# A graph layer on one core: the last step cut to one range of 384 nodes

## What was changed

The last step (number 65, counted from 0) covers one window, nodes 99616 to 99999, in place of four. For it there is one load and one store of 384 rows, 2 gathers in place of 7, statistics of 3 node tiles (2 instructions in place of 6) and of 2 far tiles (1 in place of 4), two hit tiles, one window of h, z, product and output. The store waits for the stores of step 64, as the first one of the last step did. In the prologue GpSimd has four small operations more and one VectorE operation more goes into the flag that tells whether the table could hold all edges; the body of the loop over steps 3 to 62 is the same. The diff without those prologue tests:

```diff
@@ -74,7 +75,9 @@
 
     STEP = GROUP * WINDOW
     STEPS = -(-N // STEP)
-    BACK = STEPS * STEP - N
+    REST = N - WINDOW
+    BACK = ((STEPS - 1) * STEP - REST, (STEPS - 1) * STEP + PAIR - (N - PAIR))
+    assert 0 < N - (STEPS - 1) * STEP <= WINDOW
     PAIRS = STEPS * PAIRS_STEP
     BLOCKS = PAIRS // TABLE_ROWS
...
@@ -357,17 +364,21 @@
             broken = edges_broken(sp)
             with sp.Fori(1, STEPS // RING - 1) as it:
                 body(it, False)
-            for s in range(STEPS - RING, STEPS + 1):
+            for s in range(STEPS - RING, STEPS):
                 for half in range(2):
                     sp.wait_ge(y_ready, s * 2 - 1 + half)
-                    if s == STEPS and half == 0:
-
-                        sp.wait_ge(stored[(s - 2) % RING], 32 * ((s - 2) // RING + 1))
-                    if s + 2 < STEPS:
+                    if s + 2 < STEPS - 1:
                         load(s + 2, (s + 2) % RING, half)
+                    elif s + 2 == STEPS - 1 and half == 0:
+                        sp.dma_start(x_in[:, RING - 1, 0], rest(x)).then_inc(x_loaded[RING - 1][0], 16)
                     store(s - 1, (s - 1) % RING, half)
-            for r in range(RING):
+            sp.wait_ge(y_ready, STEPS * 2 - 1)
+
+            sp.wait_ge(stored[RING - 2], 32 * (STEPS // RING))
+            sp.dma_start(rest(out), y[:, RING - 1, 0]).then_inc(stored[RING - 1], 16)
+            for r in range(RING - 1):
                 sp.wait_ge(stored[r], 32 * (STEPS // RING))
+            sp.wait_ge(stored[RING - 1], 32 * (STEPS // RING) - 16)
 
             with sp.If(broken != 0):
...
+            link(pool.tensor_scalar(late[:, :], base[:, :], float(PAIRS - 2), float(-BACK[0]), ALU.is_ge, ALU.mult))
+            link(pool.tensor_scalar(later_still[:, :], base[:, :], float(PAIRS - 1), float(BACK[0] - BACK[1]), ALU.is_ge,
                                     ALU.mult))
+            link(pool.tensor_scalar(whole[:, :], base[:, :], float(PAIRS - 2), None, ALU.is_lt))
             pool.wait_ge(p_chain, C)
             link(pool.tensor_scalar(base[:, :], base[:, :], float(PAIR), None, ALU.mult))
             pool.wait_ge(p_chain, C)
             link(pool.tensor_tensor(base[:, :], base[:, :], late[:, :], ALU.add))
+            pool.wait_ge(p_chain, C)
+            link(pool.tensor_tensor(base[:, :], base[:, :], later_still[:, :], ALU.add))
             pool.wait_ge(p_chain, C)
             pool.tensor_scalar(base_less[:, :], base[:, :], -0.5, None, ALU.add).then_inc(c_pool, 1)
...
@@ -512,7 +530,7 @@
                 if s >= RING:
 
                     pool.wait_ge(h_ready, (s - RING + 1) * GROUP)
-                for t in range(GS):
+                for t in range(GS if s < STEPS - 1 else SHORT_SLOTS):
                     pool.indirect_dma_start(out=x_far[:, r, t, :], out_offset=None, in_=x,
                                             in_offset=bass.IndirectOffsetOnAxis(ap=src_table[:, s, t:t + 1], axis=0)
                                             ).then_inc(gathered[r], 16)
...
-            def own_statistics(it, r):
+            def own_statistics(it, r, tiles=GT):
 
                 rows = x_in[:, r].rearrange("p w (t d) -> p d (w t)", d=D)
-                for k in range(0, GT, 2):
+                for k in range(0, tiles, 2):
                     if k * 2 % GT == 0:
                         dve.wait_ge(x_loaded[r][k * 2 // GT], it * 16 + 16)
-                    last = dve.bn_stats(stats[:, r, k:k + 2, :].rearrange("p k c -> p (k c)"), rows[:, :, k:k + 2])
+                    last = dve.bn_stats(stats[:, r, k:k + 2, :].rearrange("p k c -> p (k c)"), 
+                                        rows[:, :, k:k + 2] if k + 1 < tiles
+                                        else rows[:, :, k:k + 1].to_broadcast([P, D, 2]))
                 return last
...
@@ -818,11 +842,11 @@
 
 
 
-            def far_statistics(it, r):
-                dve.wait_ge(gathered[r], it * (16 * GS) + 16 * GS)
+            def far_statistics(it, r, slots=GS):
+                dve.wait_ge(gathered[r], it * (16 * GS) + 16 * slots)
                 rows = x_far[:, r].rearrange("p k d -> p d k")
-                for k in range(0, GS, 2):
-                    pair = rows[:, :, k:k + 2] if k + 1 < GS else rows[:, :, k:k + 1].to_broadcast([P, D, 2])
+                for k in range(0, slots, 2):
+                    pair = rows[:, :, k:k + 2] if k + 1 < slots else rows[:, :, k:k + 1].to_broadcast([P, D, 2])
                     last = dve.bn_stats(stats[:, r, GT + k:GT + k + 2, :].rearrange("p k c -> p (k c)"), pair)
...
@@ -851,18 +875,19 @@
                 M = ps[:, 4 + w0:4 + w0 + GROUP // 2, 0:TILES * A].rearrange("p w (t a) -> p w t a", t=TILES)
                 return s, w0, M
 
-            def degrees(it, r, half):
+            def degrees(it, r, half, short=False):
                 s, w0, M = half_of(it, r, half)
-                dve.wait_ge(m_ready, s * GROUP + w0 + GROUP // 2)
-                dve.reciprocal(recip[:, half], M[:, :, :, D]).then_inc(f_chain, 1)
-
-            def finish(it, r, half):
+                n = 1 if short else GROUP // 2
+                dve.wait_ge(m_ready, s * GROUP + w0 + n)
+                dve.reciprocal(recip[:, half, 0:n], M[:, 0:n, :, D]).then_inc(f_chain, 1)
+
+            def finish(it, r, half, short=False):
                 s, w0, M = half_of(it, r, half)
                 if half == 0 and not (isinstance(s, int) and s < RING):
 
                     dve.wait_ge(stored[r], it * 32)
                 dve.wait_ge(f_chain, s * 2 + half + 1)
-                for w in range(GROUP // 2):
+                for w in range(1 if short else GROUP // 2):
                     for t in range(TILES):
                         last = dve.scalar_tensor_tensor(
                             out=y[:, r, w0 + w, t * D:t * D + D], in0=M[:, w, t, 0:D],
@@ -884,34 +909,36 @@
                     after = (it, r + 1) if r < RING - 1 else (it + 1, 0)
                     old = r > 0 or not first
                     new = r < RING - 1 or not last
+                    short = last and r == RING - 1
+                    full = new and not (last and r == RING - 2)
                     if new:
                         targets(*after)
-                        own_statistics(*after)
-                        far_statistics(*after).then_inc(stats_ready, 1)
+                        own_statistics(*after, GT if full else TILES)
+                        far_statistics(*after, GS if full else SHORT_SLOTS).then_inc(stats_ready, 1)
                     if old:
                         degrees(*before, 1)
                     if new:
                         hits(*after, 0)
                     if old:
                         finish(*before, 1)
-                    copy_zT(it, r, first and r == 0)
-                    if new:
+                    if not short:
+                        copy_zT(it, r, first and r == 0)
+                    if full:
                         hits(*after, 1)
                     if new:
                         inverse(*after)
-                        early_hits(after[1], 2)
+                        if full:
+                            early_hits(after[1], 2)
                         shift(*after)
+                    if full:
                         late_hits(after[1], 2)
-                    degrees(it, r, 0)
-                    if new:
+                    degrees(it, r, 0, short)
+                    if full:
                         early_hits(after[1], 3)
-                    if new:
                         late_hits(after[1], 3)
-                    finish(it, r, 0)
+                    finish(it, r, 0, short)
 
             broken = iterations(dve, body, lambda: edges_broken(dve))
-            degrees(STEPS // RING - 1, RING - 1, 1)
-            finish(STEPS // RING - 1, RING - 1, 1)
 
             with dve.If(broken != 0):
...
-                    for w in range(GROUP):
+                    for w in range(1 if last and r == RING - 1 else GROUP):
...
             broken = iterations(act, body, lambda: edges_broken(act))
-            copy_zT(STEPS - 1, GROUP - 1, False)
+            copy_zT(STEPS - 1, 0, False)
...
-                    for w in range(GROUP):
+                    for w in range(1 if last and r == RING - 1 else GROUP):
                         sums(s, r, w, first and r == 0)
                         if w > 0:
                             product(s, w - 1, first and r == 0)
                         elif r > 0 or not first:
                             product(s - 1, GROUP - 1, first and r == 1)
             broken = iterations(pe, body, lambda: edges_broken(pe))
-            product(STEPS - 1, GROUP - 1, False)
+            product(STEPS - 1, 0, False)
```

More of the change, by code:

```diff
@@ L56 @@
 DVE_COPY = 1
+SHORT_SLOTS = 2
 RING = 3
@@ L194, in gnn_layer @@
         late = early_sb("late", [TABLE_ROWS, BLOCKS])
+        later_still = early_sb("later_still", [TABLE_ROWS, BLOCKS])
```

(20 more changed lines are left out.)

## The program it belongs to

```python
h = relu(layernorm(x))                       # x: 100000 nodes x 96, float32
messages = h[src] @ W + b                    # 150000 edges, sorted by dst
out = segment_sum(messages, dst, 100000)
deg = clip(segment_sum(ones, dst, 100000), 1)
result = x + out / deg[:, None]
```

## The kernel as it stood

| | before |
|---|---|
| time, median of 3 runs | 684.98 us |
| time of the profiled execution | 681.66 us |
| its span | 679.9 us |
| VectorE busy | 640.3 us (94%) |
| TensorE busy (matmul) | 600.1 us (88%) |
| ScalarE busy | 563.6 us (83%) |
| GpSimd busy | 485.5 us (71%) |
| chain that ended last, by engine | VectorE 37%, GpSimd 36%, issue 17%, TensorE 4%, DMA 3% |

### Profiler output for the unedited kernel

One profiled execution on the slowest core, in us unless ns is written; L12 is line 12 of the kernel. 1 busy time (PEld: TensorE's weight loads), 2 busy tenths in 40 slices (PEclk: granted clock), 3 DMA queues, 4 the chain that ended last, 5 costly groups with the idle time before them and its releaser, 6 DMA issues.

```text
span 679.9 us, 15525 instructions
## 1 busy us (share of the span) xinstructions
PE 600.1 (88%) x3784; PEld 492.2 (72%) x3784; DVE 640.3 (94%) x2644; ACT 563.6 (83%) x1535; POOL 485.5 (71%) x520
## 2 busy tenths in 40 slices
PE   2001389999999999999999999999999999999997
PEld 2001367888888888888888888888888888888876
DVE  6992769999999999999999999999999999999994
ACT  3103168999999999999999999999999999999995
POOL 7185777777777777777777777777777777777740
PEclk9555599999999999999999999999999999999999
DMA  8013126666665566666566666666666656666552
GB/s 242 10 27 98 37 73 178 158 167 175 179 176 166 158 178 173 179 176 176 164 162 176 175 178 174 162 166 174 178 178 170 168 161 177 177 176 171 158 140 89
DMA packets 89068, 105.41 MB, mean 155 GB/s; under 512 B 13046, under 2 KB 80630, under 8 KB 89050
## 3 DMA queue, kind: packets, MB, share of 16 engines
q1 hardware_dynamic: 72630, 79.11, 37.2%
q0 software_dynamic: 16000, 24.90, 18.3%
q10 hardware_dynamic: 420, 1.21, 0.5%
HBM read 64.35 MB, written 40.81 MB: 155 GB/s over the span
## 4 chain that ended last, share of the span: by engine, by line
DVE 37%; POOL 36%; issue 17%; PE 4%; DMA 3%; ACT 2%; DVEq 0%; SPq 0%; POOLq 0%; ACTq 0%
POOL x_far L516 35%; DVE y L867 11%; DVE hit L748 6%; DVE stats L575 6%; DVE stats L826 3%; DVE key L629 2%; DVE found L624 2%; DVE zT L846 2%; PE ps L1123 1%; DMA x_far<-in_x_dram,src_table 1%; DVE recip L857 1%; ACT h L1035 1%; PE ps L1099 1%; DMA e_src<-in_src_dram 1%; DVE ln L831 1%
## 5 line engine op out<-in xcount | busy, mean ns | idle before, releaser
L516 POOL DMA_INDIRECT x_far<-in_x_dram,src_table x462 | 446.3, 966 | 144.0 <-issue 139.9
L1035 ACT ACTIVATE h<-x_in,ln 128x96 f32<-128x96 f32 x780 | 304.5, 455 | 0.0
L1123 PE MATMUL ps<-Waug,zT 97*128 97x97 f32 x1584 | 213.3, 271 | 0.0
L1123 PEld LDWEIGHTS ps<-Waug,zT 97*128 97x128 f32 x1584 | 209.8, 192 | 2.8 <-DVE zT L846 0.2
L1029 ACT ACTIVATE h<-x_far,ln 128x96 f32<-128x96 f32 x462 | 192.0, 458 | 17.0 <-DVE ln L837 15.4
L748 DVE TENSOR_SCALAR hit<-node,far_n 128x360 f32<-128x360 f32 (+3 forms) x462 | 191.2, 437 | 0.1
L867 DVE SCALAR_TENSOR_TENSOR y<-ps,recip,x_in 128x96 f32<-128x96 f32 x792 | 188.9, 304 | 0.2
L1099 PE MATMUL ps<-ident,h 128*97 128x128 f32 x792 | 143.2, 290 | 7.3 <-ACT h L1035 4.0
L1001 ACT ACTIVATE zT<-ps 97x384 f32<-97x384 f32 x198 | 94.3, 476 | 22.1 <-PE ps L1106 20.2
L575 DVE BATCH_NORM_STATS2 stats<-x_in 128x6 f32<-128x192 f32 x396 | 110.2, 344 | 0.0
L1099 PEld LDWEIGHTS ps<-ident,h 128*97 128x97 f32 x792 | 95.0, 164 | 17.4 <-ACT h L1035 3.6
(11 more groups left out here) (128 smaller groups left out, 321.4 us busy)
## 6 DMA issues: line engine op xcount, KB each, us to landing
x_in<-in_x_dram SPq DMA_DIRECT2D x132, 288.0 KB, 3.3
out_dram<-y SPq DMA_DIRECT2D x132, 288.0 KB
x_far<-in_x_dram,src_table POOLq DMA_INDIRECT x462
packed<-zeros ACTq DMA_DIRECT2D x3, 394.7 KB
e_dst<-in_dst_dram SPq DMA_DIRECT2D x1, 525.0 KB, 4.5
e_src<-in_src_dram SPq DMA_DIRECT2D x1, 525.0 KB, 5.4
packed<-pairs,rank_i POOLq DMA_INDIRECT x12, 3.2
wpairs<-packed,start_i POOLq DMA_INDIRECT x6, 4.5
```

Of the source, the lines that this page charges most:

```text
L516: pool.indirect_dma_start(out=x_far[:, r, t, :], out_offset=None, in_=x, in_offset=bass.IndirectOffsetOnAxis(ap=src_table[:, s, t:t + 1], ...
L1035: done = act.activation(h[:, r, k, 0:D], x_in[:, r, w, t * D:t * D + D], ACT.Relu, bias=L[:, 2, k:k + 1], scale=L[:, 1, k:k + 1])
L1123: last = pe.matmul(ps[:, 4 + w, t * A:(t + 1) * A], zT[:, w, t * P:(t + 1) * P], Waug[:, :], start=True, stop=True)
```

## Timing with the edit

Run time went down by 1.2%.

The changed kernel takes 676.22 us (median of 6 executions, 674.42 to 677.89), the kernel before in the same set 683.62 us (6 executions, 682.8 to 686.38). The ratio is 0.9883, with a 95% interval of 0.9858 to 0.9909: 6.2 to 9.7 us less, 7.4 by the medians.

What follows compares the result with a forecast made beforehand. The end's chain of statistics, products, outputs and store was taken to bound the change: 669.1 + 2.7 + 2.5 = 674.3 us, against 679.9, so 5.6 us less. Predicted 679.4 us, range 676.4 to 682.4.

Steps and rivals of the forecast that it cites:

- The output 6.7 + 0.5 us sooner: Kernel's end: three windows fewer end compute near 670.5, not 677.2; shorter gather and statistics waits give about 0.5 us more.
- The last store's wait for the stores of step 64: Kernel's end: 288 KB issued near 669.1 land 2.7 us later, then the small store needs about 2.5: 674.3 us.
- all before the last step stays: Steady loop before the end: claimed the same, so only the end and a little of the prologue can move.
- the sum: Whole span: old end 679.9 less new end 674.3, 5.6 us saved, with nothing for the prologue.
- In the prologue the added GpSimd operations should hide behind the transfer of the edge sources: Prologue: added GpSimd operations cost nothing, since the edge source transfer lasts until 8.16 us.

## Afterwards

### Why the prediction was right in its direction and too small

The prediction was 679.4 us, 5.6 us under the time before, with a range of 676.4 to 682.4; the changed kernel took 676.22, and the kernel before, in the same set, 683.62. "The end" is here the time from VectorE's copy of step 64's targets, with which its work on that step begins, to the end of the span.

**The main cause: three windows fewer at the end.** The last step covers 160 new nodes, and the kernel before worked off 1536 for them. With one window the last output ends at 670.11 us and not at 677.21, and the end is 26.15 us in place of 32.34, 6.19 less. The changed kernel with all seven gathers put back into its last step keeps 6.0 of that (26.33 us), and is 0.9895 of the time before. So the cause is the windows. The kernel before with only two gathers in its last step had an end of 31.34 us, and a ratio of 1.0003.

**The output 6.7 + 0.5 us sooner: right in size; the reason given for the 0.5 is one of two.** The forecast let the last output come 6.7 us sooner for the three windows and 0.5 for statistics that need not wait for the last gather. Counted from the copy of step 65's targets it came 7.13 us sooner (after 13.64 us in place of 20.77), one product and half a row of outputs behind step 64's, as forecast, and the square root 0.46 us sooner (after 3.09 us in place of 3.55). The kernel before with only two gathers in its last step shows as much (22.83 us from that copy to the end of the span in place of 23.46). But in the changed kernel with all seven gathers put back VectorE still waited, 1.04 us, and the last output came as early, 13.48 us after that copy: there the last gather landed 3.38 us after GpSimd began to issue it and not 4.02, and ScalarE did not wait for the statistics. So in the changed kernel the half microsecond does not hang on the gathers left out. The load for the last step, 144 KB in place of two of 288, may be why the gather landed sooner (123 GB/s were moved in that stretch, before 171); that was not tested.

**The last store's wait for the stores of step 64: right.** The prediction let it cost 1.6 us of the 7.2 by which the outputs come sooner. The store was issued 1.71 us after the last output, and from that output to the end it took 3.99 us, before 2.69: 1.30 more. In its terms, step 64's second half was waited for until 2.64 us after its issue began (669.18 to 671.82; reckoned 2.7), and the small store was over 2.28 us after its own (671.82 to 674.1); the 2.5 us reckoned for it were an estimate that no row showed. With the last store cut down to nodes that step 64 doesn't write, and shared among the transfer engines, the end was 25.25 us, 0.9 less.

**Not seen: step 64 itself becomes shorter.** It was taken that all before the last step stays. VectorE's stretch from the copy of step 64's targets to that of step 65's took 8.52 us in place of 8.88, because GpSimd stops issuing gathers five earlier (busy there for 1.47 us in place of 6.33) and VectorE's seven hit comparisons then take 2.56 us in place of 2.92. The kernel before with two gathers shows it too (8.51), and the changed kernel with seven does not (8.90). With it the end is 7.13 - 1.30 + 0.36 = 6.19 us shorter, where the sum had 7.2 - 1.6 = 5.6.

**The step that failed: "In the prologue the added GpSimd operations should hide behind the transfer of the edge sources".** The sum put the prologue at nothing, and it gave 1.08 us. Three of the four operations are over by 4.5 us, and GpSimd then waits 1.50 us for the edge targets, so they hide. The fourth, the second operation on base_row (the table of each window pair's first node), stands far behind that transfer, at 11.51 us, and it does not delay the path but shortens it. It holds GpSimd until VectorE's big operation that marks the far edges ends, and so moves a longer operation of GpSimd, on tgt, behind a small comparison of VectorE that tgt had held for 1.0 us: the comparison takes 0.17 us in place of 1.17, and from the end of the big operation to the first maximum it is 1.96 us in place of 3.04. All three traces with the old prologue show 3.04, all five with the added operation 1.96 or 1.97. The gain is still there when the steps begin: from the end of the big operation to the copy of step 0's targets it is 61.27 to 61.75 us in the three and 59.90 to 60.64 in the five. The kernel before with that one operation added takes 682.19 us against 683.52, a ratio of 0.9982 (0.9963 to 1.0002), so that the timed runs alone would not show it. I had treated GpSimd's operations as a cost that is hidden or not; what mattered was beside what they come to stand. The Trainium skill says in "SBUF — State Buffer", section "Who interferes with whom", that VectorE and GpSimd share a pair of memory ports, that a VectorE operation with a scalar can take both in its fast modes and one with two inputs the reading one, and that whichever comes second waits for the whole of the first. The ends of tgt and of the held comparison, at 15.25 and 15.28 us, agree. That the port is what they wait for was not tested by itself; that the order decides was.

**The base.** The 5.6 us were taken from the median of three executions, 684.98; six, the same three among them, gave 683.62, 1.36 us less. That is chance, not mechanism.

6.19 us at the end and 1.08 in the prologue make 7.27, against 7.40 by the medians. The profiled pair alone shows 5.8, because there the edge sources landed later and the unchanged loop took 0.84 us longer. Of the 3.2 us by which the forecast time missed, 1.36 are the base, 1.08 the prologue, and 0.6 the end: 0.36 of step 64, and 0.3 of a store's wait that cost less than reckoned. The rest, 0.1, is open.

### What to carry to other kernels

Work that a last step does a second time is worth its full length where nothing overlaps it: here three of four windows, 6.7 us by three quarters of a step of 8.88, brought 6.19. What sets the new end is then the next thing that the long step had hidden, here the wait of one store for another. When operations are added to an engine that is off the path, read what they come to stand beside on the other engine: an operation of 12 elements cost 1 us in one order and 0.17 in the other. And take the difference of two profiles apart before it is believed: in one pair the unchanged loop moved by 0.84 us and a load by 0.37, against a real term of 1.08.

### What the runs showed of the hardware that was not expected

A store of 53 partitions (59.6 KB) moved at 8 to 25 GB/s, where stores of 128 partitions reach 394, and the span ended 4.4 us after its queue had issued everything (671.50 to 675.9); a store of 128 partitions (144 KB) was over 2.3 us after its issue began (671.82 to 674.1).

The comparisons for the hit tiles run slower while GpSimd issues gathers: the one of 480 elements a partition took 0.63 us in step 63 of the changed kernel and 0.46 in step 64, where GpSimd had stopped; the seven of a step took 2.91 and 2.56 us, and 2.95 in step 64 where all seven gathers stayed.

The same loop code, from the copy of step 2's targets to that of step 64's, took between 554.2 and 561.0 us in eight traces. The longest, of the changed kernel with seven gathers, has, from 105 us on, seven stalls in which VectorE waits for a gather; the shortest, of the kernel before, has none in those steps. Waits of VectorE in the longest, from 105 to 660 us (total us, times, longest us):

```profile
DVE stats L850 <- DMA x_far<-in_x_dram,src_table: 9.1, 7, 1.5
```

Seven gathers of 966 ns, each with 0.30 us before it, take GpSimd 8.86 us, and a step takes 8.88: the gathers have no slack. Why they fall behind in some executions and not in others was not tested.

The granted clock of TensorE is at its lower level (5 tenths, 1.2 GHz) in four of 40 slices (17 to 85 us, in and just behind the prologue; TensorE is busy for 0, 0, 1 and 3 tenths of them) in the profile of before, and nowhere in that of after. It made no difference that can be seen: of six executions of the changed kernel that with a mean granted clock of 0.994 took 675.81 us, those with 0.942 to 0.944 took 674.42 to 677.89.
